# Loading expert rows ahead of their block, splitting the beta products, and moving a widening copy to ScalarE

### Which function is being tuned?

```python
# first level, attention: causal convolutions, unit vectors, beta
q = silu(_causal_dwconv(hs @ Wq, conv_w_q))
k = silu(_causal_dwconv(hs @ Wk, conv_w_k))
v = silu(_causal_dwconv(hs @ Wv, conv_w_v))
beta = jax.nn.sigmoid(hs @ Wb)
q = q / jnp.sqrt(jnp.sum(q * q, -1, keepdims=True) + 1e-12)   # per head of 32
k = k / jnp.sqrt(jnp.sum(k * k, -1, keepdims=True) + 1e-12)
...
# first level, experts: 7 routed by the top choice, hidden 512, and one shared
routed = jnp.einsum('ebsh,ehd,ebs->bsd', hid, down_w, mask)
return ALPHA * top1_val[..., None] * routed + shared
...
# second level, experts: two choices of 8 per token, hidden 352
for e in range(num_experts):
    h = jax.nn.silu(xe @ w1[e]) * (xe @ w3[e])
    out = out + h @ w2[e] * m
```

### What was edited?

The first four row loads of an expert part are issued in the block before it, once that part's scatter has landed, into a ring that is allocated with the routing and has two halves. The 32 beta products are made in two halves, the second after the sums of block 0, and ACT waits for both. The widening of the norms goes from DVE to ACT, between the silus of k and q. In `route`, DVE copies the totals once the product for the totals is done, and waits for the prefix product only where it adds it.

```diff
+            def widen(n):
+                act.wait_ge(inverted, n + 1)
+                need(act, norm_spread, n)
+                nc.scalar.activation(norm_x[:, :, :, :], bcast(norm[:, :, :], 3, HD), ACT.Copy).then_inc(norm_ready, 1)
+
-            def silus(n, s):
+            def silus(n, s, norms=False):
                 need(act, unit_ready, n - 1)
                 for c in ORDER:
+                    if norms and c == "q":
+                        widen(n - 1)
                     act.wait_ge(conv_step[c], LAGS * (n + 1))
...
                 if front:
-                    silus(n + 2, s)
+                    silus(n + 2, s, norms)
+                elif norms:
+                    widen(n + 1)
...
-            act.wait_ge(beta_sum, 1)
+            act.wait_ge(beta_sum, 2)
             nc.scalar.activation(m.beta[:, :, :].rearrange("b h t -> b t h"), pB, ACT.Sigmoid).then_inc(beta_done, 1)
             roots(0)
+            widen(0)
...
                 nc.vector.reciprocal(norm[:, :, :], norm[:, :, :]).then_inc(inverted, 1)
-                dve.wait_ge(inverted, n + 1)
-                need(dve, norm_spread, n)
-                nc.vector.tensor_copy(norm_x[:, :, :, :], bcast(norm[:, :, :], 3, HD)).then_inc(norm_ready, 1)
...
+            def betas(positions):
+                for t in positions:
+                    last = nc.tensor.matmul(pB[:, t, :], lhsT=env.xlnT[:, t::S], rhs=wb[:, :], start=True, stop=True)
+                last.then_inc(beta_sum, 1)
+
             project(0)
-            for t in range(S):
-                last = nc.tensor.matmul(pB[:, t, :], lhsT=env.xlnT[:, t::S], rhs=wb[:, :], start=True, stop=True)
-            last.then_inc(beta_sum, 1)
+            betas(range(S // 2))
             project(1)
             sums(0, 0)
+            betas(range(S // 2, S))
             pe.wait_ge(beta_done, 1)
...
+        self.ring = sb(name + "_ring", [P, min(2, self.parts), LOOP, D])
...
+    def load_rows(self, sp, q, n, j):
+        sp.dma_start(self.ring[:, q % 2, j, :], self.slots_in[q][bass.ds(n * P, P), :]).then_inc(self.here[q][j], 16)
+
+    def load_first_rows(self, sp, q):
+
+        sp.wait_ge(self.scattered[q], 16 * self.choices * self.part_tiles[q])
+        for j in range(LOOP):
+            self.load_rows(sp, q, j, j)
...
             r.load_experts(sp, *experts)
+            if first_rows is not None:
+                first_rows(sp)
...
-            dve.wait_ge(counted, 2)
+            dve.wait_ge(counted, 1)
             st.then(nc.vector.tensor_copy(total[:, :, :, :], pN[:, :, :, :]))
...
+            dve.wait_ge(counted, 2)
             st.then(nc.vector.tensor_tensor(place[:, :, :, :], place[:, :, :, :], pC[:, :, :, :], ALU.add)).wait()
...
-            for j in range(RING):
-                load(j, j)
             tiles(sp, body)
+            if q + 1 < r.parts:
+                r.load_first_rows(sp, q + 1)
             for j in range(RING):
                 sp.wait_ge(gone[j], 16 * N4)
...
                     if loads is not None:
                         loads(sp, env)
+                        r.load_first_rows(sp, 0)
```

More of the change, by code:

```diff
@@ L1679, in __init__ @@
         self.loaded = env.semaphores.keep(name + "_loaded")
+        self.here = [[env.semaphores.keep(f"{name}_here{q}{j}") for j in range(LOOP)] for q in range(len(parts))]
+        self.scattered = [env.semaphores.keep(f"{name}_scattered{q}") for q in range(len(parts))]
     def zero_slots(self, eng, zero):
@@ L1710, in load_experts, with route @@
         self.all_loaded = 16 * (2 + len(self.chunks))
+    def load_rows(self, sp, q, n, j):
[4 more added lines that the diff above has]
+            self.load_rows(sp, q, j, j)
     def tile(self, q, t):
         return self.first_tile[q] + t
-def route(nc, env, r, transposed, biased, const_in, experts, make_rows=None, pool_work=None):
+def route(nc, env, r, transposed, biased, const_in, experts, make_rows=None, pool_work=None, first_rows=None):
     K, name, TILES, Q, PT = r.choices, r.name, max(r.tiles), r.parts, max(r.part_tiles)
@@ L1932, in run_slots @@
     name += str(q)
-    slots_in, slots_out = r.slots_in[q], r.slots_out[q]
+    slots_out = r.slots_out[q]
     with ExitStack() as own:
         sb, ps, sem = make_alloc(env, own)
-        rows = sb(name + "_rows", [P, RING, D])
+        rows, here = r.ring[:, q % 2, :, :], r.here[q]
         xT = sb(name + "_xT", [P, 2, P])
@@ L1949, in run_slots @@
         pY = ps(name + "_pY", [P, 512])
-        here = [sem(f"{name}_here{j}") for j in range(RING)]
         gone = [sem(f"{name}_gone{j}") for j in range(RING)]
@@ L1989, in _ @@
         def _(sp):
-            def load(n, j):
-                sp.dma_start(rows[:, j, :], slots_in[bass.ds(n * P, P), :]).then_inc(here[j], 16)
             def body(n, j, k):
@@ L1996, in body @@
                 if after(n, RING):
-                    load(n + RING, j)
-            for j in range(RING):
-                load(j, j)
+                    r.load_rows(sp, q, n + RING, j)
             tiles(sp, body)
+            if q + 1 < r.parts:
+                r.load_first_rows(sp, q + 1)
             for j in range(RING):
@@ L2157, in l0_feed_forward @@
         shared_in = env.semaphores.keep("e_shared_in")
-        scattered = env.semaphores.keep("e_scattered")
         fetched = [env.semaphores.keep(f"e_fetched{n}") for n in range(NB)]
@@ L2280, in collect @@
                 count_rows(nc, env, range(NT - TILES_BLK, NT))
-        shared_expert(0, lambda pool: scatter_rows(pool, r, 0, lambda k, t: env.xln[:, t, :], scattered), weigh, load_level1)
+        shared_expert(0, lambda pool: scatter_rows(pool, r, 0, lambda k, t: env.xln[:, t, :], r.scattered[0]), weigh, load_level1)
         run_slots(nc, env, r, 0)
@@ L2297, in l1_feed_forward @@
         const_in = env.semaphores.keep("f_const_in")
-        scattered = [env.semaphores.keep(f"f_scattered{q}") for q in range(r.parts)]
         fetched = [env.semaphores.keep(f"f_fetched{n}") for n in range(NB)]
@@ L2306, in scatter @@
         def scatter(pool, q, made=None):
-            scatter_rows(pool, r, q, lambda k, t: rows[:, r.tile(q, t), k, :], scattered[q], made)
+            scatter_rows(pool, r, q, lambda k, t: rows[:, r.tile(q, t), k, :], r.scattered[q], made)
         scaled = env.semaphores.keep("f_scaled")
@@ L2315, in scale_rows @@
                     nc.vector.tensor_tensor(rows[:, g, k, :], env.xln[:, g, :], bcast(r.weight[:, k, g], 2, D), ALU.mult).then_inc(scaled, 1)
-        route(nc, env, r, True, True, const_in, (i["L1_ffn_w1"], i["L1_ffn_w3"], i["L1_ffn_w2"]), scale_rows, lambda pool: scatter(pool, 0, scaled))
+        route(nc, env, r, True, True, const_in, (i["L1_ffn_w1"], i["L1_ffn_w3"], i["L1_ffn_w2"]), scale_rows, lambda pool: scatter(pool, 0, scaled), lambda sp: r.load_first_rows(sp, 0))
         def beside(q):
```

### What does the profiler show before the change?

How to read it: one execution, slowest core, us unless ns; L and a number is a source line. 1 busy time by engine, 2 the same in 40 slices (tenths; PEclk the granted TensorE clock), 3 DMA queues, 4 the chain that set the end, 5 groups by cost and what they waited for, 6 DMA issues and landing times. The chain is left out here.

```text
span 1807.0 us, 58040 instructions
## 1 busy us (share of the span) xinstructions
PE 1412.7 (78%) x21410; PEld 1081.6 (60%) x21410; DVE 1252.3 (69%) x3909; ACT 995.4 (55%) x2595; POOL 614.2 (34%) x622
## 2 busy tenths in 40 slices
PE   3888888888768636888648999689978963299983
PEld 2666666666556524344426996456657851289983
DVE  6798899989748795476562554646667877566654
ACT  3788888888646324566322553268546742155541
POOL 3455545554311103333115003312105620646063
PEclk8899999999869767899769999799999986599997
DMA  7223332332010320000065111246100003123232
GB/s 164 50 74 89 78 73 72 88 81 61 3 21 2 113 74 2 1 2 1 1 178 131 44 48 43 70 139 181 55 5 3 0 1 96 53 88 103 59 99 90
DMA packets 131910, 114.59 MB, mean 63 GB/s; under 512 B 18120, under 2 KB 120336, under 8 KB 131600
## 3 DMA queue, kind: packets, MB, share of 16 engines
q1 hardware_dynamic: 125584, 99.42, 20.2%
q0 software_dynamic: 6144, 12.60, 2.4%
HBM read 84.69 MB, written 27.30 MB: 62 GB/s over the span
## 5 line engine op out<-in xcount | busy, mean ns | idle before, releaser
L478 ACT ACTIVATE a_prob<-a_prob,a_bias 128x256 f32<-128x256 f32 x512 | 253.2, 499 | 14.6 <-DVE a_score_l L560 14.5
L540 DVE CUSTOM_DVE_ANT_0 a_prob<-a_pS,a_mask_f 128x256 f32<-128x256 f32 x512 | 186.2, 420 | 28.5 <-PE a_pS L671 18.4
L443 POOL TENSOR_TENSOR a_spreader<-a_share,a_qmask 128x512 f32<-128x512 f32 x64 | 65.8, 1049 | 196.7 <-DVE a_share L577 196.7
L436 POOL TENSOR_SCALAR a_mask_f<-a_mask_i 128x1028 f32<-128x1028 int32 x32 | 119.0, 3718 | 5.1 <-issue 2.5
L671 PE MATMUL a_pS<-a_ctxT,a_q_heads 32*32 32x256 f32 x4096 | 98.0, 394 | 24.9 <-DVE a_top L540 12.2
L682 PE MATMUL a_pA<-ident,a_prob 128*128 128x128 f32 x512 | 96.3, 311 | 6.6 <-ACT a_probT L487 4.1
L682 PEld LDWEIGHTS a_pA<-ident,a_prob 128*128 128x128 f32 x512 | 71.8, 208 | 47.8 <-issue 47.2
L478 ACT ACTIVATION_READ_ACCUMULATOR a_prob<-a_prob,a_bias 128x1 f32 x512 | 97.8, 191 | 0.0
L2141 POOL DMA_INDIRECT f_rows<-f_slots_out,f_slot x64 | 62.8, 981 | 91.8 <-issue 68.8
L567 DVE COPY a_probT<-a_pB 128x512 f32<-128x512 f32 x128 | 88.1, 688 | 6.3 <-PE a_pB L686 6.2
L2132 POOL DMA_INDIRECT f_slots_in<-f_rows,f_slot x64 | 65.4, 1021 | 70.0 <-issue 41.2
(11 more groups left out here) (535 smaller groups left out, 4049.8 us busy)
## 6 DMA issues: line engine op xcount, KB each, us to landing
a_mask_i<-in_mask_Bx1xSxS_ik SPq DMA_DIRECT2D x128, 128.5 KB, 4.3
a_ctx_n<-in_ctx SPq DMA_DIRECT2D x32, 512.0 KB, 4.2
c_ctx_n<-in_ctx SPq DMA_DIRECT2D x16, 512.0 KB, 3.9
xln<-in_ctx SPq DMA_DIRECT2D x16, 512.0 KB, 3.9
f_slots_in<-zero SPq DMA_DIRECT2D x22, 256.0 KB, 3.2
f_rows<-f_slots_in SPq DMA_DIRECT2D x88, 64.0 KB, 1.9
f_slots_out<-f_res SPq DMA_DIRECT2D x88, 64.0 KB, 1.6
e_slots_in<-zero SPq DMA_DIRECT2D x10, 256.0 KB, 3.1
```

Source lines behind the costliest of these rows:

```text
L436: nc.gpsimd.tensor_scalar(mask_f[:, s, :, :], mask_i[:, o, :, :], 0.0, MASKED, ALU.is_equal, ALU.mult).then_inc(maskf_ready, 1)
L478: last = nc.scalar.activation(prob[:, s, b, g, :], prob[:, s, b, g, :], ACT.Exp, bias=bias[:, s, m:m + 1], scale=SCALE, accum_out=total[:, ...
L540: last = nc.vector.tensor_tensor_reduce(prob[:, s, b, g, :], pS[:, g, e, :], mask_f[:, s, b, 0:KC * P], 1.0, LOWEST, ALU.add, ALU.max, top ...
```

### How long did it take before?

| | |
|---|---|
| time, median of 3 runs | 1805.31 us (1803.33 to 1805.99) |
| the profiled execution's time | 1808.76 us |
| its span | 1807.0 us |
| PE busy | 1412.7 us, 78% |
| DVE busy | 1252.3 us, 69% |
| ACT busy | 995.4 us, 55% |
| POOL busy | 614.2 us, 34% |
| loads of rows for the experts, second level | 88 of 64 KB, median 1.9 us to landing |

### What did the forecast say?

The kernel's blocks run one after another, so a block's savings should reach the end. Terms of 3.8, 2.4, 2.5 and 2.2 us were summed to 10.9 of 1805.3 us, giving 1794.5 us, range 1789.5 to 1800.

### What happened to the run time?

The edit saved 0.63% of the run time.

The changed kernel takes 1794.99 us (median of 7 runs, 1794.41 to 1799.86) where the kernel before took 1805.77 us in the same comparison (7 runs, 1803.33 to 1808.86). The ratio is 0.9937 (95% interval 0.9925 to 0.9948), so it is 10.8 us faster by the medians.

A forecast was written before the change was run, and what follows sets the result against it.

The forecast's parts named there:

- Split and first widening: Start of the projection: moving half the beta products starts block 1's projection about 6.9 us earlier; net saving 3.8 us.
- Widening on ACT, steady steps: Steady projection blocks: moving DVE's 0.69 us widening copy to ACT gains 0.4 us for each of six blocks, 2.4 us.
- Routing: Routing: waiting for the totals alone gives about 1.7 us in the level-1 layer, 0.8 in level-0; 2.5 us.
- First rows: Expert parts: earlier loads give about 1.1 us at second and third part, 0.1 at level 0; together 2.2 us.
- warned-of way to the other side: Projection loop: widening and spread become longest chain, 1.5 us for each of eight blocks, lower clock longer; about 1810 us; slower 0.03.

### Why was the prediction right, and where a term of it was not?

The prediction said 1794.5 us, with 1789.5 to 1800 as the range; measured were 1794.99 us, against 1805.77 us before. Its main step held, and that of the routing too. The widening in the steady steps, forecast as a gain of 2.4 us, made them slower, and the first expert rows gave less than half of their 2.2 us. That the sum still fell within 0.5 us of the measurement is luck: the split gave more than forecast, and a part of the 10.8 us is not accounted for by any of the steps. (Its additions are 0.1 us off in two places, 2.3 us for the rows and 1794.4 us for the sum, which changes nothing.)

**The main cause is the split of the beta products.** Ahead of the second block's projection, PE made all 64 matmuls of beta in 13.82 us, while DVE sat idle for 10.23 us and ACT for 8.85. With half of them moved behind the first block's sums of squares, DVE's idle time was 3.30 us. Here a block is a step of 512 tokens, and the spread of the norms is PE's transposition of the widened norms into place. The kernel before with the split alone took 1801.49 us where the kernel before took 1806.72 (ratio 0.9975, 0.9962 to 0.9988), and the whole change with the products together again took 1801.66 us (ratio 0.9978 against the whole change's 0.9937, and their intervals do not meet). By these times the split is worth about 5 us alone (4.5 by the ratio) and about 7 in company. By the traces the first spread of the norms, counted from the projection's first product, comes 5.7 us sooner alone (31.44 and 25.76 us) and 5.3 in company (32.57 and 27.27); the whole stage is 7.25 us shorter alone (109.35 and 102.10) and 4.73 in company (108.53 and 103.80), but two kernels with the same instructions there differ by 2.67 us.

**Split and first widening: 3.8 us were forecast.** The prediction took off from the 6.9 us that the second projection starts sooner what the second half then costs ahead of the sigmoid, and the slower widening. In the traces the first spread came 27.27 us after the projection's first product instead of 31.44, 4.2 us sooner. The sigmoid now does wait for PE, 1.64 us, as forecast. The step holds and was undersized. It took the sigmoid to start at 535.6 us in the trace before, but that is the start of a table load of 1.28 us; the sigmoid itself starts at 536.89. In the changed kernel this load is done (526.97 to 528.25) while ACT waits for PE, so it costs nothing there. Two kernels have the rest of the change and differ in the split alone, with the projection of the second block equally fast in both (5.26 us from its start to the sums, against 4.53 in the kernel before). Between these two the first spread comes 5.3 us sooner; the slower first widening then costs 0.2 us (27.27 and 27.05).

**Widening on ACT, steady steps: 2.4 us were forecast (0.4 us for each of six steps), and five steady steps became 0.9 us slower.** This is the step that failed, in what it took the later spread to hold up. The prediction priced the instruction nearly rightly, 1.1 to 1.2 us for 1.04, and named the danger, that the spread comes later; it then took as the only cost that DVE's products into unit vectors may wait. In the trace they hardly wait (0.5 us in five steps). But the projection of the next block is queued on PE behind the spread, the sums behind that, and the root and the reciprocal behind the sums. So the spread, 2.90 us behind the reciprocal instead of 1.12, came back as a wait of DVE for the root: 4.6 us in five steps instead of 0.9. What was left of the gain was 0.55 us in the three steps with the granted clock at 1.00 in both kernels (28.40 and 27.85 us), 0.18 us a step instead of 0.4. The last two steps lost 1.5 us (19.14 and 20.60): PE waited 2.70 us for the widened norms instead of 1.02, and the granted clock of the fourth step was 0.88 instead of 1.00. With the widening back on DVE and the rest of the change kept, PE waited 1.02 us again, the clock was 1.00 and the five steps took 47.54 us as before, instead of 48.45. All three kernels that widen on ACT have this wait and a lower clock in the fourth step, none of the three that widen on DVE; no run parts the late widening from the clock, so their shares of the loss stay open. Over the whole stage and in the kernel's time the move can't be told from nothing: with DVE widening the kernel took 1796.09 us, ratio 0.994 (0.9919 to 0.9962), and the stage lengths of the two kinds of kernel overlap. The reading behind the forecast was also a little off: DVE was said to have no idle time in a step of 9.2 us, but every second step takes 9.88 us, and DVE was busy 45.95 us of the five steps' 47.54.

The Trainium skill, "ScalarE: Activation LUTs", section "What ACT_TABLE_LOAD costs", gives an ACTIVATE with immediate scale and bias 186 ns and 0.833 ns per element, from which 1024 elements would take an estimated 1.04 us. The trace agrees: 1.04 us.

**Routing: 2.5 us were forecast.** From the start of the product of the totals to the copy it was 3.86 us before and 2.15 after in the second level, 2.16 and 1.30 in the first: 2.6 us. The step holds. No run undid this part by itself. Every kernel that has it shows 2.15 and 1.30 us; the kernel with the split alone, which has it not, shows 3.65 and 2.16, so by that one it is 2.4 us.

**First rows: 2.2 us were forecast, 1.0 us was found in the traces, and in other places.** The prediction gave 1.1 us to each of the second and third part, nothing to the first, because there SyncE's issuing would hold up the end of the block. What it left out is that SyncE holds up the end of the block at the second and third part as well. At the second part its four issues take 1.86 us, in place of a wait of 1.1 us for the last result to land; ACT's first copy of gate weights, the start of the new block, comes 0.83 us later than before (3.86 instead of 3.03 us after the last result copy), and what the waiting rows then save is used up: 5.53 us before the second turned tile (the second tile of rows that PE has transposed and ACT copies), 5.54 with the loads in the block. At the third part it is 5.53 and 5.55. At the first part, where nothing was expected, the delay is 0.62 us (from the last scatter to ACT's first gate copy 5.40 us, with the loads in the block 4.78), but there the wait for the rows had been longer, and 0.61 us was gained (7.68 and 7.07). In the first level the loads are issued before the block's last addition and delay nothing (1.91 and 1.93 us from it to the gate copy); 0.36 us was gained. The kernel with the rows loaded in their block again took 1797.65 us, ratio 0.9946 (0.9928 to 0.9964), in agreement with a small gain.

**The warned-of way to the other side did come true in part**: it was that the widening and the spread become the longest chain, at 1.5 us for each of eight blocks, and that TensorE stays at its lower clock for longer. The longer chain through PE is there, and a lower clock in the fourth of the five steady steps. The last two steps together cost 1.5 us more than before, which is the price that was named for one block.

**What the terms leave.** The stage of the projection is 5.55 us shorter in the trace (109.35 and 103.80), the routing 2.6, the rows 1.0. That is 9.1 us of 10.8 by the medians and of 13.5 in the two profiled executions, and the first of these terms is uncertain by the 2.67 us above. The rest is not shown to be the change's. 2.46 us of it lie ahead of the projection, in work that the change leaves alone (its first product starts at 508.69 and 506.23 us); the kernel with the split alone started that product 1.7 us early as well. Another 2.2 us lie in the second half of the first level's shared expert, where the code is the same, see below.

### What carries over to other kernels?

Work taken from the busiest engine shortens a step of a loop by less than its own time when its result comes later for it (0.18 us a step here, for a copy of 0.69 us): ask which engine has queued something behind the consumer, follow that queue round to the next step, and look whether PE's wait grows. Loads issued ahead of a barrier by an engine that must itself reach the barrier trade their landing time against their issuing time; they gain where that engine would otherwise idle well ahead of the barrier. A batch of small products that nobody needs yet is worth splitting when the next step's producer stands behind it in the same queue; here it was so even though the consumer of the batch then waited 1.64 us.

### What did the runs show of the hardware?

TensorE's granted clock and the lengths of stages moved together, by microseconds, in stages that have the same instructions. The second half of the shared expert, from the last result copy of the experts to the last weighted addition, has in both kernels 192 matmuls. Views by windows of the kernel before, then of the changed one (busy us and instructions of each engine, granted clock as a share of the higher level, DMA share, GB/s):

```profile
1104.20:1164.10 59.90, 47.82 (x192) 30.17 (x192) 28.29 (x62) 9.56 (x16) 31.46 (x32) 0.85 0.14 37
```

```profile
1095.60:1153.30 57.70, 45.63 (x192) 28.72 (x192) 28.27 (x62) 9.55 (x16) 32.01 (x32) 0.91 0.14 38
```

The granted clock is 0.85 in one and 0.91 in the other (1.0 is the level of 2.4 GHz, 0.5 that of 1.2), PE is busy 2.2 us longer in the kernel before and the stretch is 2.2 us longer. It is no effect of the code there: the kernel with the split alone, which leaves this stage as it was, had it 2.6 us shorter than the kernel before.

The same shows in the projection. The split alone and the whole change with DVE widening have the same code in that stage, yet it took 102.10 and 104.77 us. Their windows from the projection's first product to the first masking product, in this order:

```profile
507.00:546.40 39.40, 35.28 (x264) 27.35 (x264) 22.05 (x36) 18.34 (x27) 8.85 (x19) 0.74 0.03 5
```

```profile
507.40:548.70 41.30, 37.19 (x264) 28.25 (x264) 22.00 (x35) 18.28 (x26) 8.79 (x19) 0.71 0.03 5
```

Again the same 264 matmuls, a granted clock of 0.74 and 0.71, and 1.9 us between them. So a single pair of traces can't price a part of 1 or 2 us by a stage's length; short intervals with the same granted clock repeat to a few hundredths (the routing's, with 0.50 in both kernels, the blocks' beginnings). The Trainium skill, "TensorE: Matmul & The Clock Gate", section "What's actually happening", says that the count of matmuls at the lower level differs from run to run of one kernel. These traces agree in so far as they show it between kernels with the same instructions in the stage; no kernel here has two traces.

SyncE needed 1.86 us to issue four loads of 64 KB, about as long as one takes to land (a median of 1.9 us in the second level before). The Trainium skill, "DMA: Bandwidth & Descriptors", section "Issuing engines are not separate DMA queues", calls the sequencer's time to initiate a DMA usually small relative to the DMA itself. For one load the trace shows about a quarter (0.46 us of 1.9); for four behind one another the issues add up to a whole landing time, and at the end of a block that was what the others waited for.
